# Twelve layers in one program: the query projection of layer 1 put ahead of other products, and layer 3's stacks carried by DMA

**Profiler page.** How to read it: one execution, slowest core, us unless ns; L and a number is a source line. 1 busy time by engine, 2 the same in 40 slices (tenths; PEclk the granted TensorE clock), 3 DMA queues, 4 the chain that set the end, 5 groups by cost and what they waited for, 6 DMA issues and landing times.

```text
span 336.5 us, 5175 instructions; the slowest of 8 cores (330.1 to 336.5 us)
## 1 busy us (share of the span) xinstructions
PE 301.6 (90%) x1909; PEld 189.3 (56%) x1909; DVE 180.7 (54%) x388; ACT 169.3 (50%) x347; POOL 58.2 (17%) x79
## 2 busy tenths in 40 slices
PE   6797899999997879989999889997989798989887
PEld 2466777754445335555556647973455464546685
DVE  0564356285667668777777438615832215614452
ACT  1526354357443666756667545544664173633422
POOL 1524169403669600000000000000000000000000
PEclk9789899999999999999999999999999999999999
DMA  7996000000000000000000045000000000000000
GB/s 167 310 326 217 0 2 3 0 0 2 0 0 0 1 2 0 3 0 2 2 3 0 3 183 216 0 2 0 1 2 0 0 0 2 3 0 0 2 0 8
DMA packets 2328, 12.30 MB, mean 37 GB/s; under 512 B 512, under 2 KB 640, under 8 KB 1920
## 3 DMA queue, kind: packets, MB, share of 16 engines
q1 hardware_dynamic: 2304, 11.98, 10.6%
HBM read 11.91 MB, written 0.07 MB: 36 GB/s over the span
## 4 chain that ended last, share of the span: by engine, by line
PE 59%; DVE 16%; ACT 9%; issue 8%; DMA 3%; POOL 3%; SPq 1%; DVEq 0%; ACTq 0%; POOLq 0%
PE psum L806 5%; PE psum L1339 5%; PE psum L1320 3%; PE psum L1219 3%; PE psum L218 3%; PE psum L742 3%; PE psum L989 3%; PE psum L1400 3%; DMA w_sb<-in_weights 3%; POOL big L1111 3%; PE psum L230 2%; PE psum L755 2%; PE psum L1323 2%; ACT squares L243 2%; PE psum L2105 2%
## 5 line engine op out<-in xcount | busy, mean ns | idle before, releaser
L218 PE MATMUL psum<-ident 128*128 128x512 bf16 x188 | 49.8, 380 | 0.0
L1461 DVE TENSOR_REDUCE negmax<-psum 128x1 f32<-128x384 f32 (+3 forms) x48 | 28.6, 598 | 11.8 <-PE psum L1323 11.5
L989 PE MATMUL psum<-x_pad,w_sb 128*128 128x512 f32 x64 | 29.3, 599 | 0.5 <-DVE big L1061 0.5
L1428 ACT ACTIVATE expd<-psum,negmax 128x384 f32<-128x384 f32 (+3 forms) x41 | 21.1, 540 | 13.8 <-DVE negmax L1461 13.6
L218 PEld LDWEIGHTS psum<-ident 128*128 128x128 bf16 x188 | 18.1, 99 | 15.9 <-issue 1.7
L806 PE MATMUL psum<-vals,probT 128*128 128x27 f32 (+7 forms) x148 | 20.5, 276 | 0.0
L852 DVE TENSOR_REDUCE smax<-psum 128x4 f32<-128x308 f32 x28 | 13.2, 473 | 12.4 <-PE psum L742 12.4
L806 PEld LDWEIGHTS psum<-vals,probT 128*128 128x128 f32 (+1 forms) x148 | 18.4, 191 | 2.1 <-issue 2.0
L1766 POOL MEMSET big<- 128x4 f32 x1 | 0.1, 104 | 112.8 <-DVE x_pad L309 112.8
L742 PE MATMUL psum<-kheads,qT 128*128 128x308 f32 (+1 forms) x72 | 19.1, 384 | 0.3
L989 PEld LDWEIGHTS psum<-x_pad,w_sb 128*128 128x128 f32 x64 | 11.5, 191 | 13.1 <-issue 8.6
(11 more groups left out here) (383 smaller groups left out, 623.8 us busy)
## 6 DMA issues: line engine op xcount, KB each, us to landing
w_sb<-in_weights SPq DMA_DIRECT2D x1, 3264.0 KB, 10.9
w_sb<-in_weights SPq DMA_DIRECT2D x1, 2048.0 KB, 17.8
w_sb<-in_weights SPq DMA_DIRECT2D x1, 1104.0 KB, 20.6
w_sb<-in_weights SPq DMA_DIRECT2D x1, 896.0 KB, 10.0
w_sb<-in_weights SPq DMA_DIRECT2D x1, 832.0 KB, 22.2
w_sb<-in_weights SPq DMA_DIRECT2D x1, 720.0 KB, 23.3
w_sb<-in_weights SPq DMA_DIRECT2D x1, 704.0 KB, 11.8
ints_sb<-in_ints SPq DMA_DIRECT2D x1, 512.0 KB, 11.8
```

Source lines behind the costliest of these rows:

```text
L218: nc.tensor.matmul(bank[b].rearrange("p (n c) -> p n c", n=4), ident16[:, :], ident16[:, :].unsqueeze(1).broadcast_to([P, 4, P]), start=Tr ...
L989: nc.tensor.matmul(bank[n], w("l0f_w1", 512 * e + P * blk, 512 * e + P * blk + P), x_all, start=True, stop=True)\
L1428: ins = nc.scalar.activation(l1a_exp[u % 3][:, keys * n:keys * n + keys], bank[u % 3][:, keys * n:keys * n + keys], ACT.Exp, bias=negmax[u ...
L1461: nc.vector.tensor_reduce(negmax[u % 3][:, 0:nh], bank[u % 3][:, 0:nh * keys].rearrange("p (h k) -> p h k", h=nh), X, ALU.max, negate=True ...
```

**Starting point.**

| what | value |
|---|---|
| two timed runs | 335.62 and 339.09 us |
| the profiled execution | 338.54 us, span 336.5 us on core 0, 330.1 to 335.4 us on the others |
| PE, DVE, ACT, POOL busy, share of the span | 90%, 54%, 50%, 17% |
| DMA queue q1 | 11.98 MB, 10.6% of 16 engines |
| chain that ended last, by engine | PE 59%, DVE 16%, ACT 9%, issue 8%, DMA 3%, POOL 3% |
| granted clock of PE, 16 to 22 us / 33 to 38.4 us, core 0 | 0.68 / 0.68 |
| granted clock of PE, 120 to 190 us, core 0 | 1.00 |
| context features on PE (L541 to L543), at 20.19 us | 0.57, 0.39 and 0.39 us |
| last 8 blocks of `out_c` on PE (L456 x16), from 29.17 us | 1.95 us |
| late context values on PE (L567, L569), from 27.84 us | 1.27 and 0.38 us |
| one step of layer 1 in its steady part, 45.59 to 53.46 us | scores (L742) start at 45.59, 47.56, 49.53, 51.50 us |
| x loaded by DMA, 256 KB | 2.7 us from issue to landing |
| first reduction of the second group of heads in layer 3 (L1461) | 140.29 us |

**Computes.**

```python
def _L0_xattn_ref(x, context, g1, b1, g2, b2, Wq, Wkv, Wout, bout):   # layer 1
    xn, cn = _layer_norm(x, g1, b1), _layer_norm(context, g2, b2)
    q = xn @ Wq                                    # 8 heads of 64
    k, v = jnp.split(cn @ Wkv, 2, axis=-1)         # 77 rows of context
    ...
    attn = jax.nn.softmax(jnp.einsum('bhid,bhjd->bhij', q, k) * scale, axis=-1)
    out = jnp.einsum('bhij,bhjd->bhid', attn, v)
    ...
    return out @ Wout + bout

def _L1_attn_ref(x, wq, bq, ...):                  # layer 3
    B, S, E = (2, 256, 128)
    H, DC, DR = (16, 32, 128)                      # 16 heads of 8
    ...
    q = _gelu(jnp.concatenate([q_c, q_r], axis=-1)).reshape(b, s, H, HD).transpose(0, 2, 1, 3)
    k = _gelu(jnp.concatenate([k_c, k_r], axis=-1)).reshape(b, s, H, HD).transpose(0, 2, 1, 3)
    scores = jnp.einsum('bhqd,bhkd->bhqk', q, k) * scale
    scores = jnp.where(causal[None, None], -jnp.inf, scores)
    attn = jax.nn.softmax(scores, axis=-1)
    out = jnp.einsum('bhqk,bhkd->bhqd', attn, v)
    return out.transpose(0, 2, 1, 3).reshape(b, s, E) @ wo + bo

x = _layernorm(x + _L0_attn_ref(...))              # layer 0
x = _layernorm(x + _L0_xattn_ref(x, ctx_1024, ...))   # layer 1
x = _layernorm(x + _L0_ffn_ref(...))               # layer 2
x = _layernorm(x + _L1_attn_ref(x, ...))           # layer 3
...
```

**Modification.** Layer 1: the products are placed anew. After the gate product of layer 0 only the keys of the context come ahead of layer 0's output product; the values of layer 1 come around the projection of stream 0; the projection of stream 1, the context features, the centred weights in three groups and the late context values are put into the steps 0 to 4 of layer 1, and the transposes of layer 10's features (`ROUND_STEP`) into the steps 5 to 7 rather than 0 to 2. PSUM banks change with that, and the ScalarE and VectorE work on these products moves to the same steps.

Layer 3: TensorE builds only the stacks of the first two pairs of heads per side (the heads 0, 8, 1 and 9, which now make the first group). The others are written as parts to a tensor in DRAM by twelve DMAs, and read back by sixteen, on SyncE's queue, into the rows of the stacks. The heads are renumbered (`l1a_head`), the order of the products in a stack is changed, the selection matrix is smaller, and the last multiplication of each batch of results becomes two.

```diff
-        OUT_GROUPS = ((3, range(0, 2)), (5, range(2, 6)), (4, range(6, 10)), (2, range(10, OUT_BLOCKS)))
+        OUT_GROUPS = ((3, range(0, 2)), (2, range(2, 6)), (3, range(6, 10)), (2, range(10, OUT_BLOCKS)))
...
+        def ctx_keys_pe(pe):
+
+            pe.wait_ge(sig("ctx_normed"), 1)
+            pe.wait_ge(sig("out_kept"), OUT_FIRST_KEPT)
+            loaded(pe, "l0x_kv")
+            for n in range(4):
+                mm = nc.tensor.matmul(bank[3][:, M * n:M * n + M], w("l0x_kv", P * n, P * n + P), ctx_n[:, 0:M], start=True, stop=True)
+            mm.then_inc(sig("ctx_products"), 1)
 
         def ctx_features_pe(pe):
 
-            pe.wait_ge(sig("l0a_biased"), 3)
+            x_ready(pe, batch[0], 1)
             loaded(pe, "l2x_k")
             for n in range(2):
-                nc.tensor.matmul(bank[2][:, M * n:M * n + M], w("l3x_fm", P * n, P * n + P), ctx_sb, start=True, stop=True)
-            nc.tensor.matmul(bank[2][:, 2 * M:3 * M], w("l1x_k"), ctx_sb, start=True, stop=True)
-            nc.tensor.matmul(bank[2][:, 3 * M:4 * M], w("l2x_k"), ctx_sb, start=True, stop=True).then_inc(sig("ctx_products"), 1)
-
...
+        def ctx_values_pe(pe, half):
+
+            for j in range(PART_CHUNKS):
+                hs, rows = heads_of(j, PART), rows_of(j, PART)
+                at = 512 + 64 * (PART * half + hs[0])
+                mm = nc.tensor.matmul(vals0_psum(half, j)[0:rows, :], ctx_n[:, P * j:P * j + rows],
+                                      w("l0x_kv", at, at + 64 * len(hs)), start=True, stop=True)
+            if half == 1:
+                mm.then_inc(sig("ctx_products"), 1)
 
...
+        OUT_STEP, LATE_STEP, ROUND_STEP = 1, 4, 5
+
+        def ctx_beside_pe(pe, step):
+            if step == 0:
+                l0x_q_pe(pe, 1)
+            if step == 1:
+                ctx_features_pe(pe)
+            if OUT_STEP <= step < OUT_STEP + 3:
+                n = step - OUT_STEP + 1
+                if n < 3:
+                    l0x.wait(pe, "q_kept", 2)
+                    pe.wait_ge(sig("l0x_q_kept_too"), 2)
+                else:
+                    pe.wait_ge(sig("out_kept"), OUT_FIRST_KEPT + 1)
+                out_pe(pe, n)
+            if step == 2:
+                pe.wait_ge(sig("ctx_vals_kept"), 1)
+                x_ready(pe, batch[1], 1)
+            if step == LATE_STEP:
+                ctx_late_pe(pe)
+            n = step - ROUND_STEP
+            if 0 <= n < len(L3_ROUNDS):
+                pe.wait_ge(sig("ctx_kept"), 4 + n)
+                for i, (half, j) in enumerate(L3_ROUNDS[n]):
+                    mm = nc.tensor.transpose(bank[7][0:rows_of(j), P * i:P * i + P], feats3[:, half, P * j:P * j + rows_of(j)], ident)
                 mm.then_inc(sig("ctx_products"), 1)
-
-        def ctx_round_act(act, step):
-            if step < len(L3_ROUNDS):
-                act.wait_ge(sig("ctx_products"), 5 + step)
+            if step == ROUND_STEP + 2:
+                pe.wait_ge(sig("ctx_vals2_kept"), 1)
+
+        def ctx_beside_act(act, step):
+            if step == 0:
+                l0x_q_keep(act, act_copy, 1, 0).then_inc(sig("cross_q_kept"), 1)
+            if step == 2:
+                ctx_act(act)
+            if OUT_STEP <= step < OUT_STEP + 3:
+                out_act(act, step - OUT_STEP + 1)
+            n = step - ROUND_STEP
+            if 0 <= n < len(L3_ROUNDS):
+                act.wait_ge(sig("ctx_products"), 5 + n)
                 act.wait_ge(sig("filled"), 9)
-                for i, (n, j) in enumerate(L3_ROUNDS[step]):
-                    ins = nc.scalar.activation(vals3[0:rows_of(j), n, j, :, 0:16],
+                for i, (half, j) in enumerate(L3_ROUNDS[n]):
+                    ins = nc.scalar.activation(vals3[0:rows_of(j), half, j, :, 0:16],
                                                bank[7][0:rows_of(j), P * i:P * i + P].rearrange("p (h d) -> p h d", d=16), ACT.Copy)
                 ins.then_inc(sig("ctx_kept"), 1)
 
+        def ctx_beside_dve(dve, step):
+            if step == 0:
+                ctx_values_dve(dve)
+                l0x_q_keep(dve, nc.vector.tensor_copy, 1, 1).then_inc(sig("l0x_q_kept_too"), 1)
+            if step == LATE_STEP:
+                ctx_late_dve(dve)
+
...
+        def l0x_q_pe(pe, s):
+            pe.wait_ge(sig("pre_normed"), s + 1)
+            if s == 1:
+                pe.wait_ge(sig("kheads0"), 1)
+            for n in range(4):
+                mm = nc.tensor.matmul(l0x_q_psum(s, n // 2)[:, n % 2, :], w("l0x_q", P * n, P * n + P), batch[s].resid, start=True, stop=True)
+                if n % 2:
+                    mm.then_inc(sig("cross_q_made"), 1)
+
         def l0x_pe(pe):
-            pe.wait_ge(sig("ctx_kept"), 4)
-            for n in (2, 3):
-                out_pe(pe, n)
+            ctx_values_pe(pe, 0)
             loaded(pe, "l0x_q")
-
-            pe.wait_ge(sig("ctx_vals2_kept"), 1)
-            pe.wait_ge(sig("out_kept"), OUT_KEPT)
-            for s, st in enumerate(batch):
-                pe.wait_ge(sig("pre_normed"), s + 1)
-                for n in range(4):
-                    mm = nc.tensor.matmul(l0x_q_psum(s, n // 2)[:, n % 2, :], w("l0x_q", P * n, P * n + P), st.resid, start=True, stop=True)
-                    if n % 2:
-                        mm.then_inc(sig("cross_q_made"), 1)
-            for st in batch:
-                x_ready(pe, st, 1)
-            cross_pe(pe, l0x, ctx_round_pe)
+            l0x_q_pe(pe, 0)
+            ctx_values_pe(pe, 1)
+            cross_pe(pe, l0x, ctx_beside_pe)
 
...
         def l0x_act(act):
-            for n in (2, 3):
-                out_act(act, n)
-            for s in range(2):
-                l0x_q_keep(act, act_copy, s, 0).then_inc(sig("cross_q_kept"), 1)
-            cross_act(act, l0x, ctx_round_act)
+            l0x_q_keep(act, act_copy, 0, 0).then_inc(sig("cross_q_kept"), 1)
+            cross_act(act, l0x, ctx_beside_act)
 
         def l0x_dve(dve):
-            for s in range(2):
-                l0x_q_keep(dve, nc.vector.tensor_copy, s, 1).then_inc(sig("l0x_q_kept_too"), 1)
-            cross_dve(dve, l0x)
+            l0x_q_keep(dve, nc.vector.tensor_copy, 0, 1).then_inc(sig("l0x_q_kept_too"), 1)
+            cross_dve(dve, l0x, ctx_beside_dve)
 
...
+        def l1a_head(s):
+            return HALF * (s % 2) + s // 2
...
-        PRODUCTS = [(0, 0), (0, 1), (1, 0), (1, 1), (0, 2), (2, 0), (1, 2), (2, 1)]
+
+        PRODUCTS = [(1, 0), (2, 1), (0, 2), (0, 0), (1, 1), (1, 2), (2, 0), (0, 1)]
         ROWS = 8 * len(PRODUCTS)
 
-        select = w_sb[:, LAST_START:LAST_START + 3 * 16 * ROWS].bitcast(BF16).rearrange("p (a s h r) -> p a s h r", a=2, s=3, h=16)
-        assert LAST_START + 3 * 16 * ROWS <= COL["l0f_g"][0]
+        BY_SELECT = 2
+        select = w_sb[:, LAST_START:LAST_START + 3 * 2 * BY_SELECT * ROWS].bitcast(BF16)\
+            .rearrange("p (a s h r) -> p a s h r", a=2, s=3, h=2 * BY_SELECT)
...
-        STACK_STEPS = (0, 2, 4, 9)
-        HG_UNITS = len(L1A_UNITS) // (16 // HEADS4)
...
+        laid_out = nc.dram_tensor("laid_out", [2, 2, 3, 8, HALF - BY_SELECT, T], BF16).ap()
+
+        def part_runs(which):
+            runs, first = [], 0
+            for g in range(1, len(PRODUCTS) + 1):
+                if g == len(PRODUCTS) or PRODUCTS[g][1 - which] != PRODUCTS[g - 1][1 - which] + 1:
+                    runs.append((first, g, PRODUCTS[first][1 - which]))
+                    first = g
+            return runs
+
+        def l1a_stacks_out_sp(sp, which, s):
+            for b in range(2):
+                sp.dma_start(laid_out[which, b, s].rearrange("d n t -> n d t"),
+                             parts[which][ROWS * b + 8 * BY_SELECT:ROWS * b + ROWS, s, :]).then_inc(sig("l1a_laid_out%d" % which), 16)
+
+        def l1a_stacks_back_sp(sp, which):
+            sp.wait_ge(sig("l1a_laid_out%d" % which), 16 * 2 * 3)
+            for g0, g1, s in part_runs(which):
+                for b in range(2):
+                    sp.dma_start(stacks[which][ROWS * b + 8 * g0:ROWS * b + 8 * g1, BY_SELECT:, :],
+                                 laid_out[which, b, s:s + g1 - g0].rearrange("s d n t -> (s d) n t")).then_inc(sig("l1a_stacked_late"), 16)
+
+        def l1a_stacks_sp(sp):
+            for which in range(2):
+                sp.wait_ge(sig("l1a_gelu"), (2, 5)[which])
+                l1a_stacks_out_sp(sp, which, 0)
+            for which in range(2):
+                sp.wait_ge(sig("l1a_gelu"), 6 + which)
+                l1a_stacks_out_sp(sp, which, 1)
+            for which in range(2):
+                sp.wait_ge(sig("l1a_turned"), 9 + which)
+                l1a_stacks_out_sp(sp, which, 2)
+            for which in range(2):
+                l1a_stacks_back_sp(sp, which)
+
+        STACKED_LATE = 16 * 2 * sum(len(part_runs(which)) for which in range(2))
...
-        def stack_at(u):
-
-            hg, step = u // HG_UNITS, u % HG_UNITS
```

(95 more changed lines are left out.)

14 lines of the change are left out of this document (3 added, 11 removed).

**Predicted.** Layer 3 was taken as bound by TensorE's order and bank exchange with VectorE, the stretch ahead of layer 1 by TensorE products others queue behind: 337.4 - 9 - 3 = 325.5 us, plus one for stalls, 326.5 us; range 321.5 to 332.5.

**Effect.** The edit saved 1.1% of the run time.

| | kernel before | changed kernel |
|---|---|---|
| time, median | 337.74 us (10 runs, 335.62 to 339.44) | 333.81 us (11 runs, 331.94 to 335.47) |
| ratio, 95% interval | | 0.9885 (0.9856 to 0.9913) |
| spans of the cores in the profiled execution | 330.1 to 336.5 us | 324.4 to 333.3 us |

The kernel is 3.9 us or 1.15% faster; 326.5 us was forecast. Executions in which the cores of one die ran at a lower clock than the others are left out of every comparison, which leaves two executions each for the run without the DMAs and for the one that does not wait for them.

The account below looks back on a forecast made before the run.

Parts of the forecast that it names:

- two terms: Net gains forecast: 9 us in layer 3, 3 us ahead of layer 1.
- The products leave the path: Layer 3: three groups of heads become like the fourth, 3 x 3.3 = 10 us less; net 9 us.
- the divisions in two pieces: Layer 3: dividing in two pieces gives back about 1 us of the 10 us gained.
- The stacks land just in time: Layer 3: stacks land at 129 to 135 us, before the second group asks at some 137 us.
- TensorE asking: Layer 3: the second group asks for its stacks at 140.29 us before the change, at some 137 us after.
- The hop out: Layer 3: writing the parts out should take about 3 us, as x did; last parts ready near 121 us.
- The hop back: Layer 3: reading 1.5 MB takes 5 us at 300 GB/s, twice that as an estimate for rows of 1 KB.
- The clock behind a wait: Layer 3: if reads land 15 us late, TensorE stands still and loses its clock: about 341 us.
- the case against the forecast: Strongest way to slower: sixteen small-row reads by eight cores land 15 us late, near 152 us; about 341 us.
- Ahead of layer 2: Ahead of and inside layer 1: first scores about 8 us earlier, some 5 us not hidden inside the steps; net 3 us.
- The 8 us: Ahead of layer 1: output product 3.6 us sooner, projection starts when the norm ends; first scores about 8 us earlier.
- the 5 us given back: Inside layer 1's steps: moved products cost TensorE 7 us again, of which some 5 us are not hidden.

**Why the prediction was wrong.**

**The main cause.** The change takes twelve stack products of layer 3 (three matmuls each) off TensorE and brings their results back through a tensor in DRAM, by twelve DMAs out and sixteen back, and those arrive late. TensorE waits 0.9 to 4.1 us for the last read, and on the five cores that wait 1.7 us or more its clock falls to the lower level, which costs 2.4 to 3.4 us more. With the DMAs left out and the score products pointed at stacks already built, layer 3 takes 65.4 us on six cores instead of 73.0 (66.2 and 68.5 on the others), and the kernel 329.8 and 330.0 us. In the changed kernel it takes 66.5 to 72.5 us, and the slowest core sets the time: 333.8 us against 337.7. So 3.9 us of the 7.3 that are missing to the forecast of 326.5 lie here; with the reads in time the kernel would have come within the range of 321.5 to 332.5. Nearly all of the rest are two terms that were taken too large by 1.5 us each.

**The products leave the path: right, but 7.5 us and not 9.** The forecast read 15.58 us for the third group of heads, which had four stack products, and 12.26 for the fourth, which had none; it took the difference three times, 10 us, less 1 us for the divisions in two pieces. Against the trace of before, core 3 of the run without the DMAs has 10.82 us in the first group instead of 12.71, 13.53 in the second instead of 16.56 and 12.50 in the third instead of 15.58. These are 1.9, 3.0 and 3.1 us, together 8.0. Some 0.5 us come back between the groups and behind the last, which leaves 7.5. The first group gave least.

**The stacks land just in time: the step that failed.** Counted from the first score product of layer 3, the forecast had the first read issued at once (3 us after the last part is ready), the last read landed 5 to 11 us later, and TensorE asking 13.4 us later. On core 3 of the changed kernel that product starts at 122.4 us. The first read was issued 2.4 us behind it, the last landed 15.6 us behind it, and TensorE asked after 12.5 us. So three terms were off:
- The hop out took 5.4 us from the last part (119.4 us) to the first read (124.8 us), not 3. Each of its twelve DMAs holds SyncE's queue for 0.70 us, and the queue was busy with them from 115.3 to 124.7 us. The tenth of them, the last that the first reads need, landed at 124.8 us too, 2.32 us behind the end of its issue. The Trainium skill, "DMA: Bandwidth & Descriptors", Anatomy of one DMA, gives about 2.0 us of fixed cost for a DMA of the GpSimd path, most of it the receipt of the write; the row agrees in size, though this write went by SyncE's queue and the row cannot split it.
- The hop back took 13.2 us for 1.5 MB, first issue to landing, at a share of 0.97 of the engines and 160 GB/s in its middle. The forecast had 5 to 10 us, the upper end for rows of 1 KB; the rows were of 6 KB, so what made them slow is not what the forecast allowed for.
- TensorE asked 0.9 us earlier than forecast. The forecast took 140.29 us for the first reduction of the second group before the change, which is the second one (the first is at 138.60 us), and took 3.3 us off for the first group, which gave 1.9. These two errors nearly cancel by luck; and TensorE's product starts 0.6 us ahead of the reduction.

With the same sixteen reads at half the bytes no core waits, and the kernel takes 329.2 us: the transfer made the hop back late, and the issue of the reads did not.

**The clock behind a wait: named, but only for the case against the forecast.** The forecast kept it for a landing 15 us late. It came with waits of 1.7 to 4 us. Core 1 waited 3.93 us and needed 72.46 us for layer 3, where a core with full clock and no wait needs 65.44: that leaves 3.1 us for the clock. Core 4 waited 0.97 us and needed 66.46, the wait and nothing more. With twelve idle products put into the wait the clock stays at 1.00 from 134 to 150 us on every core.

**Ahead of layer 2: 3 us forecast, 1.5 us found, and not for the reason given.** The forecast took 8 us off ahead of layer 1's first scores and gave 5 us back inside its steps. The 8 us were read on core 0, the slowest, whose clock was at 0.68 from 16 to 22 and from 33 to 38 us: layer 0's output product waited 3.6 us there for its turn, and the projection took 5.38 us. On core 4 at full clock the same rows are 2.6 us and 3.69 us. There the first scores came 5.0 us earlier, the steps of layer 1 took 5.6 us longer, and layer 2 started 0.7 us later. So the 5 us given back were nearly right, and the 8 us were not for a core at full clock. With this part alone the kernel has a ratio of 0.9956, while the median core stays at 332.7 us: it helps the cores whose clock had fallen, and the metric is the slowest core.

**What remains open.** The hop back took 11.2 us on core 4 and 14.3 on core 6, which is the whole difference between a wait of 1 us and one of 4. Why it differs, and why an engine needs longer for a byte with 1.5 MB than with half of it, was not tried; counted from its own start each core reads its stacks in the same few microseconds, and a run in which fewer cores read at a time would show whether they hinder one another. How short a wait can be before the clock falls stays open as well: with layer 3 changed alone a core that waited 1.55 us had a mean clock of 0.81 behind it and needed 69.3 us, while core 2 of the changed kernel waited 1.59 us and kept its clock.

**What to carry to other kernels.**

Work moved from TensorE to a chain of DMAs is worth its products only if the last byte lands before TensorE asks, and the time of asking moves forward by what was removed: add up issue, landing of the first hop, and bytes over a rate that was measured with such DMAs on all cores at once, and leave a margin for the worst of eight cores. A wait of 2 to 4 us on TensorE cost about twice itself here, since the clock fell behind it. Idle products in the wait kept the clock, but with 2.7 us of them a core needed 68.1 us for layer 3 where one that waited 1 us without them had needed 66.5, and that the kernel gains by them was not shown (331.96 us, ratio 0.9857, 0.9776 to 0.9939, against 0.9885). Before a term is read from the slowest core, look at the clock of that stretch there, and read the same rows on a core at full clock.

**What was not expected of the hardware.**

- One of the DMAs of 48 KB from SBUF to DRAM holds its issuing queue for 0.70 us, one back, of 48 to 144 KB, for 0.42 us (medians of 12 and 16 on core 3). While the twelve go out the DMA share is 0.19 to 0.27 on core 0 of the changed kernel (112 to 120 us), and 53 to 73 GB/s move: bound by their issue.
- The reads, 256 rows of 6 KB in all, came back at about 160 GB/s with the DMA engines 0.97 busy. With rows of 3 KB and half the bytes they were 0.31 busy at 92 GB/s, and the last weights, 128 rows of 25.5 KB, move at 418 GB/s with the engines 0.99 busy (202 to 206 us on core 0 of the trace of before). So a busy DMA engine says little on how much it moves, and the length of the rows alone does not order these three.
- With the stack products gone from the loop, or most of them, the clock falls in some cores as layer 3 begins, with no DMA wait near: 0.50 from 122 to 134 us on core 2 of the run that read back half of the bytes, where layer 3 took 71.3 us instead of 65.4. In the trace of before the worst mean of this stretch (120 to 134 us) is 0.88, on one core. TensorE is less busy there: 12.76 of 14 us on core 3 with nobody waiting for the DMAs, 13.42 on the same core with the changed part ahead of layer 2 alone, where the products are in place. Whether that is the reason was not tried.
